# Query projection by three products of rounded parts, one schedule position later, and clearing in half-size tiles, in a fused attention and mixture-of-experts kernel

**Profiler page.** How to read it: one execution, slowest core, us unless ns; L and a number is a source line. 1 busy time by engine, 2 the same in 40 slices (tenths; PEclk the granted TensorE clock), 3 DMA queues, 4 the chain that set the end, 5 groups by cost and what they waited for, 6 DMA issues and landing times.

```text
span 1044.6 us, 16944 instructions
## 1 busy us (share of the span) xinstructions
PE 949.6 (91%) x5508; PEld 643.0 (62%) x5508; DVE 670.5 (64%) x1906; ACT 733.9 (70%) x1133; POOL 402.1 (38%) x347
## 2 busy tenths in 40 slices
PE   5899999999999999988889999999999999998950
PEld 3234545455454545443678888888888888887840
DVE  4225286564838554665985887766776766678946
ACT  3799788777878877777665665666666666677836
POOL 4101020513222040324137357655445554554536
PEclk9899999999999999999999999999999999999985
DMA  8678816447181684803134246856655556567739
GB/s 290 139 249 245 264 47 213 136 103 260 44 278 54 234 298 115 303 21 127 67 112 118 77 138 171 204 152 164 189 128 128 135 132 143 139 177 202 207 78 272
DMA packets 58207, 171.15 MB, mean 164 GB/s; under 512 B 10512, under 2 KB 27408, under 8 KB 52240
## 3 DMA queue, kind: packets, MB, share of 16 engines
q1 hardware_dynamic: 39210, 138.01, 40.0%
q0 software_dynamic: 18768, 31.76, 16.1%
q10 hardware_dynamic: 150, 0.41, 0.2%
HBM read 98.57 MB, written 71.57 MB: 163 GB/s over the span
## 4 chain that ended last, share of the span: by engine, by line
PE 67%; DVE 16%; ACT 7%; DMA 4%; issue 3%; POOL 2%; SPq 0%; ACTq 0%; DVEq 0%; POOLq 0%
PE PH L1808 14%; PE PS L1020 8%; PE PO L1003 8%; PE PB L1086 7%; PE PY L1839 5%; PE PB L1839 4%; ACT E L622 3%; PE PY L1840 3%; PE PA L1051 2%; PE PY L1844 2%; PE PA L1073 2%; PE PB L1840 2%; DVE HP L1749 2%; DMA WG<-experts 1%; PE PB L1120 1%
## 5 line engine op out<-in xcount | busy, mean ns | idle before, releaser
L622 ACT ACTIVATE E<-PS,VV 128x1024 f32<-128x1024 f32 x256 | 271.0, 1115 | 44.5 <-PE PS L1020 44.3
L1808 PE MATMUL PH<-XP,W1P 128*128 128x512 f32 (+1 forms) x1104 | 229.0, 365 | 13.7 <-DVE HP L1749 7.3
L1808 PEld LDWEIGHTS PH<-XP,W1P 128*128 128x128 f32 x1104 | 182.3, 190 | 54.1 <-DVE HP L1749 11.8
L1577 POOL DMA_INDIRECT choice_rows<-Y,DI x78 | 129.7, 1662 | 116.7 <-DVE Y L1709 93.9
L1020 PE MATMUL PS<-OPB,OPA 102*128 102x512 bf16 x512 | 139.7, 387 | 13.9 <-ACT E L622 7.9
L1749 DVE TENSOR_TENSOR HP<-PH,HP 128x512 fp32r<-128x512 f32 x156 | 106.8, 686 | 60.7 <-ACT HP L1655 60.3
L1650 ACT ACTIVATE PH<-PH,B 128x512 f32<-128x512 f32 (+1 forms) x184 | 107.5, 596 | 48.2 <-PE PH L1808 38.9
L1003 PE MATMUL PO<-E,VA 128*32 128x512 f32 x1024 | 136.1, 603 | 0.0
L1020 PEld LDWEIGHTS PS<-OPB,OPA 102*128 102x128 bf16 x512 | 36.6, 98 | 159.1 <-ACT E L622 83.6
L1641 ACT CAST W2P<-WG 128x512 fp32r<-128x512 f32 x92 | 56.6, 621 | 98.9 <-PE PB L1840 64.2
L485 POOL DMA_INDIRECT expert_rows<-PAY,SLOT x64 | 63.1, 986 | 140.2 <-DVE SLOT L945 71.3
(11 more groups left out here) (273 smaller groups left out, 1522.9 us busy)
## 6 DMA issues: line engine op xcount, KB each, us to landing
expert_rows<-ZERO SPq DMA_DIRECT2D x8, 4160.0 KB, 15.3
WG<-experts SPq DMA_DIRECT2D x23, 1152.0 KB, 5.5
WG<-experts SPq DMA_DIRECT2D x23, 1028.0 KB, 5.2
OPB<-q_parts SPq DMA_DIRECT2D x192, 64.0 KB
q_parts<-QP SPq DMA_DIRECT2D x48, 128.0 KB
OPA<-q_parts SPq DMA_DIRECT2D x31, 192.0 KB
choice_rows<-ZERO SPq DMA_DIRECT2D x1, 5120.0 KB, 14.6
X<-x SPq DMA_DIRECT2D x8, 512.0 KB, 8.2
```

What stands on the lines that cost most here:

```text
L622: a.activation(E[:, s % 2, h, :, :], PS[:, u % 2, :, :], ACT.Exp, scale=vec("tau_t")[:, 4 * (s // 2) + h:4 * (s // 2) + h + 1]).then_inc(e ...
L1577: g.indirect_dma_start(out=ys, out_offset=IND(ap=DI[:, t % 3, i:i + 1], axis=0), in_=Y[:, t % 2, i, :], in_offset=None, compute_op=ALU.add ...
L1808: last = m.matmul(PH[:, u % BANKS, at:at + w], W1P[:, a, k * HID + c * P:k * HID + c * P + P], XP[:, o, k, 0:w], start=(k == 0 and (a, o) ...
```

**Old kernel.**

- median of 3 runs: 1050.47 us (1047.78 to 1051.63)
- the profiled execution: its own time, its span: 1046.42 us, 1044.6 us
- busy in the span: TensorE, ScalarE, VectorE, GpSimd: 949.6, 733.9, 670.5, 402.1 us
- 200 to 260 us (attention, steady): TensorE, ScalarE, VectorE busy: 58.26, 46.58, 35.66 of 60 us
- the same in 260 to 320 us: 58.53, 46.74, 37.82 of 60 us
- matmuls of L1051 in the whole span: 64 records of float32, 590 to 697 ns each
- clears of `expert_rows`: 8 of 4,160 KB, 15.3 us to landing

**Reference program.**

```python
def _token_diffusion(x, Wqk, Wv, Wo, tau):
    qk = (x @ Wqk).reshape(b, n, H, dh).transpose(0, 2, 1, 3)      # the changed projection
    v = (x @ Wv).reshape(b, n, H, dh).transpose(0, 2, 1, 3)
    dot = jnp.einsum('bhnd,bhmd->bhnm', qk, qk)
    q2 = jnp.sum(qk * qk, axis=-1)
    logits = (2.0 * dot - q2[..., :, None] - q2[..., None, :]) / math.sqrt(dh)
    attn = jax.nn.softmax(logits * tau, axis=-1)
    return jnp.einsum('bhnm,bhmd->bhnd', attn, v).transpose(0, 2, 1, 3).reshape(b, n, d) @ Wo

x = x + _layernorm(attention_and_channel_diffusion(_layernorm(x)))
x = x + _layernorm(mixture_of_8_experts_top_2(_layernorm(x)))
```

**Modification.** From the second batch on, VectorE rounds `XT` to `XH` and takes the rest `XL` (four operations a batch, at position 2, behind what already stands there). The projection is the sum of `WQH`·`XH`, `WQH`·`XL` and `WQL`·`XH`, six matmuls a call where there were two float32 ones, and stands at positions 3 and 4; its first call waits for VectorE's parts. The first batch keeps its float32 product. The parts of the weights are made once. The clear tile `ZERO` is half as large, and each clear is two transfers.

```diff
-PRE_AT = {0: ['xt0'], 1: ['xt1'], 2: ['qk0'], 3: ['qk1'], 4: ['split0'], 6: ['sq', 'np'], 7: ['split1'], 14: ['v0'], 15: ['v1']}
+PRE_AT = {0: ['xt0'], 1: ['xt1'], 2: ['fine0', 'fine1'], 3: ['qk0'], 4: ['qk1'], 5: ['split0'], 6: ['sq', 'np'], 7: ['split1'], 14: ['v0'], 15: ['v1']}
...
-        ZERO = sb("ZERO", [P, C * ROW], f32)
+        ZERO = sb("ZERO", [P, C // 2 * ROW], f32)
...
             def clear(b):
-                sp.dma_start(rows.rearrange("(e b p r) f -> b p e (r f)", e=NE, b=B, p=P)[ds(b, 1)]
-                             .rearrange("a p e f -> (a p) e f"),
-                             ZERO[:, :].unsqueeze(1).to_broadcast([P, NE, C * ROW])).then_inc(...)
+                for half in range(2):
+                    sp.dma_start(rows.rearrange("(e b h p r) f -> b h p e (r f)", e=NE, b=B, h=2, p=P)[ds(b, 1), half]
+                                 .rearrange("a p e f -> (a p) e f"),
+                                 ZERO[:, :].unsqueeze(1).to_broadcast([P, NE, C // 2 * ROW])).then_inc(...)
...
+            def weight_parts():          # VectorE, once, behind split1 of batch 0
+                raw = WA[:, 0, :, :].rearrange("p k e -> p (k e)")
+                dve.wait_ge(qp_ready, 2)
+                v.tensor_copy(XH[:, 0, :], raw).then_inc(wq_ready, 1)
+                dve.wait_ge(wq_ready, 1)
+                v.tensor_tensor(WQL[:, :, :].rearrange("p k e -> p (k e)"), raw, XH[:, 0, :].bitcast(f32), ALU.subtract).then_inc(wq_ready, 1)
+                dve.wait_ge(wq_ready, 2)
+                v.tensor_copy(WQH[:, :, :].rearrange("p k e -> p (k e)"), XH[:, 0, :].bitcast(f32)).then_inc(wq_ready, 1)
+                dve.wait_ge(wq_ready, 3)
...
             def z1(b, par):
-                at_least(dve, pre_full, PRE_USES * (b - 1) + 2)
+                at_least(dve, pre_full, PRE_USES * (b - 1) + 4)
...
+            def fine(k):                 # VectorE
+                def step(b, par):
+                    if isinstance(b, int) and b == 0:
+                        return
+                    if k == 0:
+                        fines.at(b - 1)
+                        dve.wait_ge(pre_free, PRE_USES * b + KC)
+                    fines.did(v.tensor_copy(XH[:, k, :], XT[:, k, :]))
+                    fines.wait()
+                    v.tensor_tensor(XL[:, k, :], XT[:, k, :], XH[:, k, :].bitcast(f32), ALU.subtract).then_inc(xr_ready, 1)
+                return step
...
             def qk(m):                   # TensorE
                 def step(b, par):
...
+                    cols = slice(m * P, m * P + P)
                     for k in range(KC):
-                        i = t.matmul(ps[:, :], mat(wqk, k, slice(m * P, m * P + P)), XT[:, k, :], start=(k == 0), stop=(k == KC - 1))
+                        if m == 0:
+                            pe.wait_ge(xr_ready, KC * (b - 1) + k + 1)
+                        t.matmul(ps[:, :], WQH[:, k, cols], XH[:, k, :], start=(k == 0), stop=False)
+                        t.matmul(ps[:, :], WQH[:, k, cols], XL[:, k, :], start=False, stop=False)
+                        i = t.matmul(ps[:, :], WQL[:, k, cols], XH[:, k, :], start=False, stop=(k == KC - 1))
                     i.then_inc(pre_full, 1)
```

More of the change, by code:

```diff
@@ L167, in program @@
 def program(nc, x, weights, vecs, consts, experts1, experts2, out):
-    f32, bf16, i32, u32 = mybir.dt.float32, mybir.dt.bfloat16, mybir.dt.int32, mybir.dt.uint32
+    f32, f32r, bf16, i32, u32 = mybir.dt.float32, mybir.dt.float32r, mybir.dt.bfloat16, mybir.dt.int32, mybir.dt.uint32
     ACT, ALU, AX = mybir.ActivationFunctionType, mybir.AluOpType, mybir.AxisListType
@@ L258, in program, with below @@
         sb, pb, _ = make(mix)
+        def below(name, shape):
+            with ExitStack() as same:
+                return same.enter_context(nc.sbuf_tensor(name, shape, f32r))
+        WQH = below("WQH", [P, KC, D])
         WA = sb("WA", [P, 2, KC, D], f32)
+        XL = below("XL", [P, KC, N])
         Z1 = sb("Z1", [P, C, D], f32)
@@ L262, in program @@
         QF = sb("QF", [P, KC, N], f32)
+        XH = below("XH", [P, KC, N])
         QR = sb("QR", [P, KC, N], f32)
@@ L270, in program @@
         VA = sb("VA", [P, 2, C, H, 32], f32)
-        ZERO = sb("ZERO", [P, C * ROW], f32)
+        ZERO = sb("ZERO", [P, C // 2 * ROW], f32)
+        WQL = sb("WQL", [P, KC, D], f32r)
         E = sb("E", [P, 2, 4, 2, N], f32)
@@ L275, in program @@
         PA = pb("PA", [P, N], f32)
+        xr_links, xr_ready, wq_ready = sem("xr_links"), sem("xr_ready"), sem("wq_ready")
         wqk, wv, wo, wqkc, wvt, woc = ([(WA, i) for i in range(2)] + [(WB, i) for i in range(4)])
@@ L406, in clear @@
             def clear(b):
-                sp.dma_start(rows.rearrange("(e b p r) f -> b p e (r f)", e=NE, b=B, p=P)[ds(b, 1)]
-                             .rearrange("a p e f -> (a p) e f"),
-                             ZERO[:, :].unsqueeze(1).to_broadcast([P, NE, C * ROW])).then_inc(last_clear if isinstance(b, int) and b == B - 1 else rows_clear, 16)
+                for half in range(2):
+                    sp.dma_start(rows.rearrange("(e b h p r) f -> b h p e (r f)", e=NE, b=B, h=2, p=P)[ds(b, 1), half]
+                                 .rearrange("a p e f -> (a p) e f"),
+                                 ZERO[:, :].unsqueeze(1).to_broadcast([P, NE, C // 2 * ROW])
+                                 ).then_inc(last_clear if isinstance(b, int) and b == B - 1 else rows_clear, 16)
             def att(b, par, pos, first):
@@ L419, in att @@
                 if isinstance(b, int) and b == B - 2 and pos == 4:
-                    sp.dma_start(ys.rearrange("(p n r) e -> p n (r e)", p=P, r=C),
-                                 ZERO[:, 0:C * D].unsqueeze(1).to_broadcast([P, TOK // P // C + DUMPS // C, C * D])).then_inc(choices_clear, 16)
+                    sp.dma_start(ys.rearrange("(p n r) e -> p n (r e)", p=P, r=C // 2),
+                                 ZERO[:, 0:C // 2 * D].unsqueeze(1).to_broadcast([P, 2 * (TOK // P // C + DUMPS // C), C // 2 * D])).then_inc(choices_clear, 16)
             do = {"att": att}
@@ L478, in prefix @@
                 if isinstance(b, int) and b == B - 1:
-                    pool.wait_ge(last_clear, 16)
+                    pool.wait_ge(last_clear, 32)
                 else:
-                    pool.wait_ge(rows_clear, 16 * (b + 1))
+                    pool.wait_ge(rows_clear, 32 * (b + 1))
                 wait_alone(pool, slot_ready, b + 1, alone)
@@ L542, in step @@
                     take(b, k)
+                    at_least(act, xr_ready, KC * (b - 1))
                     affine(XT[:, k, :], bank(b, k), vec("ln1_w")[:, k:k + 1], vec("ln1_b")[:, k:k + 1]).then_inc(pre_free, 1)
@@ L676, in scales @@
                 dve.wait_ge(setup_pool, 5)
+            def weight_parts():
[7 more added lines that the diff above has]
+                dve.wait_ge(wq_ready, 3)
             early = Chain(dve, early_links, 2 * C + 2)
             pre = Chain(dve, pre_links, 2 * KC + 3)
+            fines = Chain(dve, xr_links, KC)
             def take(b, j):
@@ L726, in vector_program @@
             do["z1"] = z1
+            def fine(k):
[9 more added lines that the diff above has]
+                return step
+            do["fine0"], do["fine1"] = fine(0), fine(1)
             def qk(m):
@@ L732, in step @@
                         pre.at(b)
+                        dve.wait_ge(pre_full, PRE_USES * b + 4)
                     dve.wait_ge(pre_free, PRE_USES * b + 3 + m)
@@ L738, in step @@
                     v.tensor_tensor(QP[:, m, 2, :], QR[:, m, :], QP[:, m, 1, :], ALU.subtract).then_inc(qp_ready, 1)
+                    if isinstance(b, int) and b == 0 and m == 1:
+                        weight_parts()
                 return step
@@ L1049, in step @@
                         pe.wait_ge(w_loaded, 16)
-                    for k in range(KC):
-                        i = t.matmul(ps[:, :], mat(wqk, k, slice(m * P, m * P + P)), XT[:, k, :], start=(k == 0), stop=(k == KC - 1))
+                        for k in range(KC):
+                            i = t.matmul(ps[:, :], mat(wqk, k, slice(m * P, m * P + P)), XT[:, k, :], start=(k == 0), stop=(k == KC - 1))
+                        i.then_inc(pre_full, 1)
+                        return
+                    if isinstance(b, int) and b == 1:
+                        pe.wait_ge(wq_ready, 3)
+                    cols = slice(m * P, m * P + P)
+                    for k in range(KC):
+                        if m == 0:
[3 more added lines that the diff above has]
+                        i = t.matmul(ps[:, :], WQL[:, k, cols], XH[:, k, :], start=False, stop=(k == KC - 1))
                     i.then_inc(pre_full, 1)
@@ L1528, in sync @@
                 sp.wait_ge(begun["s_full"], UNITS * B)
-                sp.wait_ge(begun["rows_clear"], 16 * (B - 1))
-                sp.wait_ge(begun["last_clear"], 16)
+                sp.wait_ge(begun["rows_clear"], 32 * (B - 1))
```

(5 more changed lines are left out.)

**After the run.** New time over old: 1.0519, so slower.

The kernel with the change takes 1102.86 us (median of 4, 1097.97 to 1104.74) against 1049.12 us before (median of 4): ratio 1.0519, 95% interval 1.049 to 1.0549, slower by 54 us. I had forecast 1079 us, at most 1088.

The account below looks back on a forecast made before the run. TensorE, busy 58 of 60 us of the steady attention, was taken to set the time. Five passes (about 28 us), about 2 more, less half a microsecond, gave 1050.5 + 30, a little less: 1079 us, range 1064 to 1088.

Parts of the forecast that it names:

- the sign: Whole kernel: the change makes it slower, chance 0.89; the same 0.04, faster 0.07.
- TensorE would wait 5 to 6 us in five batches: At the projection's new place, position 3: TensorE arrives at about 323.3, VectorE's parts at 328.6 and 329.8; waits 5 to 6 us.
- about 2 in the pass without late work: Attention pass without the late work: it loses about 2 us, beside five loop passes that carry the whole chain.
- the product of rounded parts saves 4 to 5 us: Projection on TensorE: six rounded matmuls save 0.3 to 0.4 us a call, 4 to 5 us over seven batches.
- counting on to the output projection, six steps at the measured lengths: From the wait to the output projection: TensorE arrives some 5.7 us later, saving taken off; about 28 us over five passes.
- the clears and the weights' parts lie off the path: Clears and the weights' parts: they lie off the path, so no time was added for them.

**Why the prediction had the sign and half the size.**

The kernel became slower by 54 us (1049.1 to 1102.9) mainly because TensorE, which sets the time of the attention, now waits, in six of seven batches, for rounded rows that VectorE makes only behind its other work of that position. With the same number of rounded matmuls, but on operands for which TensorE does not wait, the kernel took 1069.1 us: the wait and the half clock behind it cost 34 us.

- **That TensorE would wait 5 to 6 us in five batches, and about 2 in the pass without late work (the end of batch b-2): right.** I had read it from VectorE's chain before the change, which ends 12 us after TensorE's channel product. Measured: 5.13, 5.18, 5.13, 5.18 and 5.03 us, and 1.76 in that pass; 27.4 us in all. With the parts made 3.2 us earlier in VectorE's order the wait fell to 2.0 us and the time to 1085.3 us.
- **That the product of rounded parts saves 4 to 5 us: right.** Two kernels without the wait, one with three rounded products and one with float32, differ by 4 us up to the last score matmul, once idle time and half clock are taken off; from call to call it is 3.36 us in place of 3.69.
- **The step that failed: "counting on to the output projection, six steps at the measured lengths".** It gave 5.7 us a batch. Those lengths were at full clock. During each wait the granted clock fell to 0.50 and TensorE worked 3.3 to 5.9 us at it afterwards: 9.14 us from the parts to the output projection, and 7.19 us when the wait was filled with other matmuls that kept the clock at 1.00. Over the attention 33.9 us of TensorE's work ran at half clock, half of which is loss: 17 us, 12 of them behind the waits for the parts, 3 behind the waits for the norms and 2 behind the stall at the back edge. The kernel before had none behind 36 us. This is the largest term missing from the sum. The 5.7 us themselves were right at full clock: from the transposes of position 1 (before L1040 at 317.76, after L1083 at 286.07) to the output projection TensorE took 12.46 us before and 19.99 after, and the difference of 7.5 us, less the 1.95 of half clock, is 5.6.
- **A second term was not in the sum: split0.** I followed the moved work only to the projection. split0, in which VectorE splits the projected rows for the scores, went from position 4, where VectorE did it while it waited for TensorE, to position 5, behind that wait, and it delays the copy of the norms for which TensorE waits two positions on: 2.1 to 2.3 us in each of five batches, 9 us in all above the kernel before. With split0 alone put back the kernel took 1093.5 us, 9.3 us less.
- **A third: the back edge of the loop.** In the second lap TensorE's longer instruction stream is fetched again, and at the lap's start TensorE stands still for 5.0 us, with 4.0 us of work at half clock behind it. The kernel before with 38 idle instructions added to TensorE had the same stall and took 1058.1 against 1050.8 us.
- **That the clears and the weights' parts lie off the path: nothing speaks against it.** The kernel with the clears in halves, VectorE's operations and the float32 product starts its last score matmul 16.0 us later than before, and its idle time and half clock already make 17.8. The halved clears were not run alone.

The sum over the attention, from the two traces: waits for the parts 27.4, for the norms 9, back edge 5, other waits 4, and half clock 17 make 62 us; the last matmul of the scores starts 57.5 us later, and the 5 us between them are the shorter product. The three missing terms are 31 us. My forecast of 28.5 us is 29 short of those 57.5, so that they cover the gap and 2 us more. Of the whole it was short by 24, because what follows the attention took 2 us less after than before in these two executions, which lie 55 us apart where the medians lie 54.

**What to carry to other kernels.**

When a step moves in an in-order stream, ask of every operation behind it who waits for it, not only of the step itself: work done in the shadow of a wait is free, the same work one position on is not. Where a change makes TensorE wait, price the wait with the half clock behind it, from rows at that level. And where a loop's second lap fetches no instructions, that is an asset which a few instructions more, ahead of the loop and in it, can lose.

**What the runs showed of the hardware.**

- Thirty-eight instructions that do no work cost 7.3 us, once: with them TensorE's instructions are fetched in the second lap, and at the loop's back edge it stands still for 5.47 us, with 4.9 us of work at half clock behind that. The kernel before kept its whole loop on TensorE without a fetch between 260 and 340 us.
- An idle time of 2.2 us was enough in some passes to bring TensorE to half clock for about 4 us, and in others of the same kernel it was not: with the float32 product three of five such waits were followed by stretches at 0.50. Behind waits of 2.0 us it was four of five, with the parts made earlier. Even the wait of 1.8 us in the pass without late work was followed by half clock with split0 put back and with the waits filled, and by none in the kernel after. Waits of 1.5 to 1.7 us behind the filling matmuls kept 1.00 in all five batches.
- At full clock six rounded matmuls of 512 columns stand from 302.51 to 304.19 us at L1103 to L1105, 1.7 us; the first took 0.59 us, the others 0.40, 0.23 us apart.
